# Second residual kept in place in a doubled z, and a new order of stages around both attentions

**Trace summary.** The page is one execution under the profiler, slowest core; times in us unless marked ns, Lnnn a source line. Parts: engine busy times, 40 slices in busy tenths (PEclk is TensorE's granted clock), DMA queues, the critical chain, the costliest instruction groups (busy, mean ns, idle before and its releaser), DMA issues. The chain is left out here.

```text
span 3350.8 us, 60124 instructions
## 1 busy us (share of the span) xinstructions
PE 2760.0 (82%) x22080; PEld 1891.8 (56%) x22080; DVE 2353.0 (70%) x5922; ACT 1489.5 (44%) x2625; POOL 1196.6 (36%) x1761
## 2 busy tenths in 40 slices
PE   0778888888888888888888888888888888888875
PEld 0456555565565665555665555565555566555553
DVE  5576777766777676777676777766777766677754
ACT  0334444444444344444344544444545444444444
POOL 2333333434333333333333433333433333433331
PEclk9988998888898888998888998888998888898987
DMA  3111110111110111110111110011111011111010
GB/s 108 44 43 43 44 41 10 41 42 44 44 41 16 35 42 44 44 41 21 30 43 43 44 43 24 26 44 42 45 44 33 16 44 42 44 44 27 19 41 5
DMA packets 125115, 128.44 MB, mean 38 GB/s; under 512 B 30484, under 2 KB 111768, under 8 KB 124568
## 3 DMA queue, kind: packets, MB, share of 16 engines
q1 hardware_dynamic: 100248, 74.22, 8.0%
q0 software_dynamic: 24576, 50.38, 5.8%
HBM read 18.85 MB, written 4.98 MB: 7 GB/s over the span
## 5 line engine op out<-in xcount | busy, mean ns | idle before, releaser
L805 ACT ACTIVATE probs<-scores 128x768 f32<-128x768 f32 x512 | 401.3, 812 | 270.1 <-PE scores L1547 235.7
L1471 PE MATMUL work<-w_k,xh 128*128 128x512 f16 x1024 | 304.9, 379 | 18.6 <-DVE arena L1101 18.6
L764 ACT ACTIVATE tanh_a<-work 128x512 f32<-128x512 f32 x256 | 152.8, 597 | 345.4 <-PE work L1471 343.6
L628 POOL TENSOR_TENSOR o_sb<-arena 128x512 f32<-128x512 f32 x128 | 134.3, 1049 | 443.5 <-DVE arena L1101 443.5
L1545 PE MATMUL scores<-arena 128*128 128x256 f16 (+1 forms) x1024 | 285.5, 286 | 5.4 <-DMA arena<-o_sb 5.3
L1546 PE MATMUL scores<-q,k 70*128 70x256 f16 (+3 forms) x1024 | 276.2, 286 | 0.0
L1522 PE MATMUL work<-ident,arena 128*128 128x128 f32 x1024 | 185.9, 325 | 105.1 <-DVE arena L1154 83.4
L694 POOL DMA_DIRECT2D q<-o_sb x128 | 69.5, 543 | 494.8 <-ACT o_sb L795 494.1
L1547 PE MATMUL scores<-mask,identb 128*128 128x128 bf16 x1024 | 238.2, 249 | 0.0
L1562 PE MATMUL pv<-vs,probs 128*128 128x65 f32 x1024 | 226.8, 308 | 3.5 <-ACT probs L805 3.5
L1564 PE MATMUL pv<-vs,probs 128*128 128x65 f32 x1024 | 226.4, 307 | 0.0
(11 more groups left out here) (327 smaller groups left out, 7375.2 us busy)
## 6 DMA issues: line engine op xcount, KB each, us to landing
arena<-arena SPq DMA_DIRECT2D x512, 64.0 KB, 2.5
arena<-o_sb POOLq DMA_DIRECT2D x512, 64.0 KB, 2.4
k<-arena SPq DMA_DIRECT2D x256, 64.0 KB, 2.5
q<-o_sb POOLq DMA_DIRECT2D x256, 64.0 KB, 2.2
x_load<-in_L_attn_x SPq DMA_DIRECT2D x32, 128.0 KB, 2.1
x_keep<-in_L_attn_x SPq DMA_DIRECT2D x32, 128.0 KB, 2.1
out<-x_keep SPq DMA_DIRECT2D x32, 128.0 KB, 1.8
arena<-in_L_attn_kconv_w SPq DMA_DIRECT2D x1, 2048.0 KB
```

What stands on the lines that cost most here:

```text
L628: pool.tensor_tensor(ksq[:, t, lo:lo + HALF], ks[:, t, lo:lo + HALF], ks[:, t, lo:lo + HALF], ALU.mult).then_inc(k_squared.sem, 1)
L764: act.activation(tanh_a[:, n % 2, :], bank[:], ACT.Tanh, scale=0.5).then_inc(tanh_kg.sem, 1)
L805: act.activation(probs[kept][:], score_banks[slot][:, :, 0:3 * P], ACT.Exp).then_inc(scores_read[slot], 1)
L1471: last = pe.matmul(out_ap, lhs(a, j), rhs(b, j), start=start and n == 0, stop=stop and n == total - 1)
```

**Starting point.**

- time, median of 3 (lowest): 3344.14 us (3343.49)
- profiled execution's own time, and its span: 3352.49 us, 3350.8 us
- TensorE matmul busy: 2760.0 us (82%)
- VectorE busy: 2353.0 us (70%)
- ScalarE busy: 1489.5 us (44%)
- GpSimd busy: 1196.6 us (36%)
- mean granted TensorE clock: 0.89

**Task.**

```python
x = x + _layernorm(_L0_attn_ref(_layernorm(x), ...))   # 16 heads of 64, forget gate, output gate
x = x + _layernorm(_L0_ffn_ref(_layernorm(x), ...))
# in _L0_attn_ref, causal; k and v go through a convolution of 4 taps:
q = group_rmsnorm(x @ Wq, qnw, H); k = group_rmsnorm(short_conv(x @ Wk, kconv_w), knw, H)
v = short_conv(x @ Wv, vconv_w)
out = softmax(q k^T * scale + decay) @ v
out = out / rms(out) * onw * silu(x @ Wg) @ Wo
# in _L0_ffn_ref (x is z in the kernel):
h = _rms(x, n1_w)
ao = attention(h), 16 heads of 8, @ wo.T
ao = ao.at[:, :, :M].set(0.0)                          # M = 32
x = x + ao                                             # x2 in the kernel
xf = _rms(x, n2_w)
moe = four experts of xf, weighted by a top-2 gate, first 32 columns 0
return x + moe
```

**Patch.**

`z` gets two buffers (the old one and the tile that was `x2`), one for each parity of the batch, and the residual, the experts' sum and the last norm are computed in it in place; ScalarE's copy of the first 32 columns goes. The stages are put in another order on every engine. The transposes of the padded q and k (`turn_pads`) go from between the gate logits and the transpose of `xf` to the end of the segment, behind the value projections; their copies go ahead of the copies of the turned y. All projections of q and k come ahead of pairs 4 to 7 of the second attention. VectorE does `residual_b` ahead of `finish`, `normalize_b` behind the last gate unit, `root_b` behind the first output copy of the first attention, `pads` ahead of the split of xfT, and `first_norm` late. The transposes of the first attention's k and q are mixed with the experts' layers.

```diff
@@ -42,14 +42,13 @@
 
 
 
-WORK = ([("A", "q00"), ("A", "k00"), ("A", "cum"), ("A", "k01"), ("A", "q01"), ("A", "k10"), ("C", "qk"), ("A", "q10"),
-         ("A", "k11"), ("A", "q11")]
+WORK = ([("A", "q00"), ("A", "k00"), ("A", "cum"), ("A", "k01"), ("A", "q01"), ("A", "k10"), ("A", "q10"), ("A", "k11"),
+         ("A", "q11"), ("C", "qk")]
         + [("A", n) for n in ("kT0", "qT0", "kT1", "qT1", "kT2", "qT2")]
         + [("B", "oB0"), ("B", "oB1"), ("A", "kT3"), ("A", "qT3"), ("B", "aT"), ("E", "down0"), ("E", "down1"),
            ("B", "wo0"), ("B", "wo1"),
-           ("A", "g00"), ("A", "g01"), ("A", "g10"), ("A", "g11"), ("X", "xT"), ("X", "gate_logits"), ("C", "kpT"), ("C", "qpT"),
-           ("B", "xfT"),
-           ("B", "route"), ("B", "e1a"), ("B", "e1b"), ("X", "v00"), ("X", "v01")])
+           ("A", "g00"), ("A", "g01"), ("A", "g10"), ("A", "g11"), ("X", "xT"), ("X", "gate_logits"),
+           ("B", "xfT"), ("B", "route"), ("B", "e1a"), ("B", "e1b"), ("X", "v00"), ("X", "v01"), ("C", "kpT"), ("C", "qpT")])
 
 SPARE = [("C", "attn_out"), ("B", "outB0"), ("C", "hT"), ("A", "v11"), ("B", "outB1"), ("C", "vv"), ("X", "v10")]
 ATTENTION = [("B", f"B{p}") for p in range(PAIRS)] + [("A", f"A{p}") for p in range(PAIRS)]
@@ -240,10 +239,10 @@
         rden = sb("rden", [P, TT, HB])
         ao = h[:].rearrange("p t (h d) -> p t h d", h=HB)
         aT = sb("aT", [P, T])
-        x2 = sb("x2", [P, TT, D])
+        x2s = [z, sb("x2", [P, TT, D])[:]]
         ss_f, t_f, rs_f = (sb(f"xf{i}", [P, TT]) for i in range(3))
         xf = sb("xf", [P, TT, D])
-        x2_sq = ex_out = xf
+        x2_sq = xf
         xfT = sb("xfT", [P, 2, T], F16)
         lg, ls, ex, pr, top = (sb(f"g{i}", [P, TT, NE]) for i in range(5))
         mx, es, er, tsum, trec = (sb(f"gs{i}", [P, TT]) for i in range(5))
@@ -326,7 +325,6 @@
         k_hi, k_lo = signal("k_hi", "C", 2), signal("k_lo", "C", 1)
         q_hi, q_lo = signal("q_hi", "C", 2), signal("q_lo", "C", 1)
         den_ready = signal("den_ready", "B", TT)
-        x2_head = signal("x2_head", "B", 1)
         x2_squared = signal("x2_squared", "B", 1)
         x2_summed = signal("x2_summed", "B", 1)
         x2_rms = signal("x2_rms", "B", 2)
@@ -709,8 +707,8 @@
 
             def square_x2(seg):
                 wait_used(pool, seg, [f"wo{t}" for t in range(TT)])
-                pool.wait_ge(x2_head.sem, seg.of(x2_head, 1))
-                pool.tensor_tensor(x2_sq[:], x2[:], x2[:], ALU.mult).then_inc(x2_squared.sem, 1)
+                x2 = x2s[seg.offset["B"] % 2]
+                pool.tensor_tensor(x2_sq[:], x2, x2, ALU.mult).then_inc(x2_squared.sem, 1)
                 pool.wait_ge(x2_summed.sem, seg.of(x2_summed, 1))
                 rsqrt(seg, x2_rms, 1, rs_f[:], ss_f[:], "xf", t_f[:])
 
@@ -724,9 +722,9 @@
                 rsqrt(seg, f_rstd, 1, rs_x[:], mv_f[:, :, 1], "ln", t_x[:])
 
             run(pool, square_k(0, 0), ("A", split_cum), ("C", rstd_o), ("C", rstd_b), square_k(0, 1), ("E", swiglu_lo),
-                ("C", square_b), ("C", weight_q), square_k(1, 0), ("C", norm_b), square_k(1, 1),
+                square_k(1, 0), square_k(1, 1), ("C", square_b), ("C", weight_q),
                 ("A", lambda s: stack_q(s, 0)), ("A", lambda s: stack_q(s, 1)), ("A", lambda s: stack_q(s, 2)),
-                ("A", lambda s: stack_q(s, 3)), ("X", rstd_a), ("E", rstd_f), ("B", square_x2),
+                ("A", lambda s: stack_q(s, 3)), ("C", norm_b), ("E", rstd_f), ("X", rstd_a), ("B", square_x2),
                 ("A", lambda s: square_o(s, 0)), ("A", lambda s: gate_o(s, 0)), ("A", lambda s: square_o(s, 1)),
                 ("A", lambda s: gate_o(s, 1)), ("B", route), ("A", lambda s: square_o(s, 2)), ("A", lambda s: gate_o(s, 2)))
 
@@ -821,11 +819,6 @@
                 act.wait_ge(out_stored.sem, seg.at("B", out_stored, 0))
                 act.wait_ge(x1_ready.sem, seg.at("B", x1_ready, 1))
                 act.activation(x1_keep[:], x1s[seg.offset["B"] % 2][:], ACT.Copy).then_inc(x1_copied.sem, 1)
-
-            def keep_head(seg):
-                act.wait_ge(z_ready.sem, seg.at("B", z_ready, TT))
-                act.wait_ge(f_norm.sem, seg.at("B", f_norm, 0))
-                act.activation(x2[:, :, 0:MUTE], z[:, :, 0:MUTE], ACT.Copy).then_inc(x2_head.sem, 1)
 
             def copy_hT(seg):
                 bank, _ = filled(seg, "hT")
@@ -932,17 +925,17 @@
                 return "A", lambda s: attention_a(s, steps)
 
             run(act, project_q("q00"), tanh_kg_of("k00"), attend_b(0, 1), tanh_kg_of("k01"), project_q("q01"), attend_b(2, 3),
-                ("C", copy_hT), tanh_kg_of("k10"), ("C", copy_qk), attend_b(4, 5), project_q("q10"),
-                ("B", lambda s: copy_outT_b(s, 0)), tanh_kg_of("k11"), project_q("q11"), attend_b(6, 7),
-                ("A", lambda s: tanh_of_v(s, 3)), ("E", fetch_gelu), gelu_of("e2a", h2a), gelu_of("e3a", h3a),
-                ("B", lambda s: copy_outT_b(s, 1)), gelu_of("e0", h0), gelu_of("e2b", h2b), ("C", copy_v), gelu_of("e3b", h3b),
-                turn("kT", k_turned, 0), turn("qT", q_turned, 0), gelu_of("e2c", h2c), ("E", fetch_exp),
-                turn("kT", k_turned, 1), turn("qT", q_turned, 1), turn("kT", k_turned, 2), turn("qT", q_turned, 2), attend_a(0),
+                tanh_kg_of("k10"), ("C", copy_hT), project_q("q10"), tanh_kg_of("k11"), project_q("q11"), attend_b(4, 5), ("C", copy_qk), ("B", lambda s: copy_outT_b(s, 0)),
+                attend_b(6, 7), ("E", fetch_gelu), gelu_of("e2a", h2a), gelu_of("e3a", h3a),
+                ("A", lambda s: tanh_of_v(s, 3)), ("B", lambda s: copy_outT_b(s, 1)), turn("kT", k_turned, 0),
+                gelu_of("e0", h0), turn("qT", q_turned, 0), gelu_of("e2b", h2b), ("C", copy_v), turn("kT", k_turned, 1),
+                gelu_of("e3b", h3b), turn("qT", q_turned, 1), gelu_of("e2c", h2c), ("E", fetch_exp), turn("kT", k_turned, 2),
+                turn("qT", q_turned, 2), attend_a(0),
                 turn("kT", k_turned, 3), attend_a(1), turn("qT", q_turned, 3), ("B", copy_aT), attend_a(2, 3),
-                ("B", keep_head), attend_a(4), tanh_kg_of("g00"), tanh_kg_of("g01"),
+                attend_a(4), tanh_kg_of("g00"), tanh_kg_of("g01"),
                 attend_a(5), tanh_kg_of("g10"), tanh_kg_of("g11"), ("X", copy_xT), attend_a(6),
-                ("X", gate), ("C", copy_k_pads), ("C", copy_q_pads), ("B", copy_xfT), attend_a(7), ("B", tanh_e1), ("B", route), ("B", hi_e1), ("B", keep),
-                v_unit(0), v_unit(1), v_unit(2), ("A", turned_y))
+                ("X", gate), ("B", copy_xfT), attend_a(7), ("B", tanh_e1), ("B", route), ("B", hi_e1), ("B", keep),
+                v_unit(0), v_unit(1), v_unit(2), ("C", copy_k_pads), ("C", copy_q_pads), ("A", turned_y))
 
 
         @block.vector
@@ -1233,10 +1226,9 @@
 
             def first_norm(seg):
 
-                x1 = x1s[seg.offset["C"] % 2]
-                dve.wait_ge(x2_head.sem, seg.at("C", x2_head, 0))
-                if "B" in seg.offset:
-                    wait_used(dve, seg, ["wo0", "wo1"])
+                x1, z = x1s[seg.offset["C"] % 2], x2s[seg.offset["C"] % 2]
+                if "E" in seg.offset:
+                    dve.wait_ge(out_ready.sem, seg.at("E", out_ready, 1))
                 for t in range(TT):
                     dve.tensor_scalar(z[:, t, :], x1[:, t, :], mv_b[:, t, 0:1], r_b[:, 0, t:t + 1],
                                       ALU.subtract, ALU.mult).then_inc(z_ready.sem, 1)
@@ -1282,11 +1274,11 @@
                                       ALU.mult).then_inc(work_freed[slot], 1)
 
             def residual_b(seg):
+                x2 = x2s[seg.offset["B"] % 2]
                 for t in range(TT):
                     bank, slot = filled(seg, f"wo{t}")
-                    dve.wait_ge(f_norm.sem, seg.at("B", f_norm, 0))
                     dve.wait_ge(z_ready.sem, seg.at("B", z_ready, TT))
-                    dve.tensor_tensor(x2[:, t, MUTE:], bank[:, 0:D - MUTE], z[:, t, MUTE:], ALU.add)\
+                    dve.tensor_tensor(x2[:, t, MUTE:], bank[:, 0:D - MUTE], x2[:, t, MUTE:], ALU.add)\
                        .then_inc(work_freed[slot], 1)
 
             def normalize_b(seg):
@@ -1294,7 +1286,7 @@
                 dve.tensor_reduce(ss_f[:], x2_sq[:], X, ALU.add).then_inc(x2_summed.sem, 1)
                 dve.wait_ge(x2_rms.sem, seg.of(x2_rms, 2))
                 for t in range(TT):
-                    dve.tensor_scalar(xf[:, t, :], x2[:, t, :], rs_f[:, t:t + 1], None, ALU.mult)\
+                    dve.tensor_scalar(xf[:, t, :], x2s[seg.offset["B"] % 2][:, t, :], rs_f[:, t:t + 1], None, ALU.mult)\
                        .then_inc(xf_ready.sem, 1)
 
             def split_xfT(seg):
@@ -1382,7 +1374,7 @@
                         bank, slot = banks[t][:2]
                         if e > 0:
                             dve.wait_ge(mixed.sem, seg.of(mixed, (e - 1) * TT + t + 1))
-                        acc = x2[:, t, MUTE:]
```

(44 more changed lines are left out.)

**Outcome.** Faster: a run takes 3.7% less time than it did.

The changed kernel takes 3218.55 us (median of 4 runs, 3217.6 to 3220.22), beside 3344.06 us for the kernel before: a ratio of 0.9626, 95% interval 0.9607 to 0.9645, or 125.5 us less. One of the four runs of the kernel before took 3657.3 us, the other three 3343.49 to 3344.14 us; the ratio goes by these three. The profiled execution took 3219.43 us, its span is 3217.7 us, its mean granted clock 0.913 after 0.89.

The account below looks back on a forecast made before the run. TensorE sets the pace only between waits: 6.9 + 1.5 - 2.0 - 1.5 - 1.3 = 3.6 us gained in a period, 115 us over 32 batches, so 3229 us, range 3120 to 3320 us.

Parts of the forecast that it names:

- all three waits go, 6.9 us: Behind the first attention: TensorE's stand-stills of 2.29, 2.39 and 2.24 us vanish, freeing up to 6.9 us in a period.
- The residual no longer stands behind the last norm: On VectorE: the residual no longer follows the last norm, which waits 2.05 us for GpSimd; TensorE's 2.29 us bank wait goes.
- the low clock gives back 1.5 us: Behind the second wait, 7.76 us of matmuls run at half speed; at most 3.9 us regained, 1.5 counted.
- 4.8 us are given back: Per period, new costs: 2.0 us at the score banks, 1.5 us at the router, 1.3 us for waits that only move.
- hold up the score banks for 2 us: Two pad copies, about 1 us each, ahead of the copies of the turned y delay the score banks about 2 us.
- the router for 1.5 us: Pads and gates ahead of the split of xfT, on which the router waits, cost about 1.5 us in a period.
- waits that move: About 1.3 us in a period set aside for waits that only change place.
- the late square root: On VectorE: the late square root falls where the engine has idle time; no size given.

**Why the prediction was right in its time, and where its parts were not.**

The forecast was 3229 us (3120 to 3320) and faster by over 2%; measured were 3218.55 us, 3.7% less than the kernel before. It rested on one reading: behind the first attention TensorE stood still three times in a period, 6.9 us together, and its clock then fell to half; the change acts on all three. The reading was right, and the time came out near; but the waits did not go where the forecast had them go, and the two sums below agree in part by luck. The forecast had 6.9 us of waits freed and 4.8 given back, 2.1 net, and 1.5 us for the clock: 3.6 us in a period. Measured were 1.8 us of waits and 2.7 us of faster matmuls, 4.5 us. Counted for all 32 batches, as the forecast counted, that would be 144 us; the first and last segments gain less, and the whole gained 125.5 us beside the 115 forecast.

**The main cause.** TensorE stands still less in the stretch behind the first attention (4.71 us of 6.92), and fewer of its matmuls run at half clock: it spends 15.75% of the time there and not 22.2%. The period falls from 100.05 to 95.54 us, 1.8 us of it waits and 2.7 us matmuls that run faster. The part that costs most when it alone is undone is the late pads, the padded q and k that are no longer split, turned and copied in this stretch: with them put back early the kernel took 3260.95 us, 42 us more than the changed one. With the order ahead of the first attention put back alone it took 3234.79 us, 16 us more, and with both put back 3281.13 us, 63 us more. The other 62 us lie between this last kernel and the one with the doubled z alone (3343.16 us), and 47 of them are one stage of VectorE: the normalization of x2 ahead of the second pair of gate units took 3327.72 us, behind it 3281.13 us.

**The parts are not independent.** The 47 us were measured with the pads early and the old order ahead of the first attention. In the changed kernel, with VectorE's whole old order of the tail (last norm, residual, input norm, normalization of x2), the time was 3217.26 us: nothing lost. Its stretch held waits of 0.51 and 2.50 us, where the kernel of 3327.72 us had 4.49 and 2.24 us. Whether the late pads or the order ahead of the first attention makes the tail's order needless is not shown, as the two were not separated there.

**Step: all three waits go, 6.9 us.** Two went (2.29 and 2.24 us to nothing), one fell from 2.39 to 0.92 us, but a wait of 3.79 us ahead of the gate logits came, which the forecast did not name. VectorE makes the low part of xT only behind the normalization of x2, and that takes 4.03 us there. With the low part of xT made first, the kernel took 3220.66 us: the wait then stood ahead of the transpose of `xf`, 4.1 us long.

**Step: the residual no longer stands behind the last norm.** It was counted with a third of the 6.9 us. The doubled z alone gave 3343.16 us (0.2%). With GpSimd's root for the last norm made ahead of that for the input norm, and VectorE's order as before, the kernel took 3331.57 us: the wait for the residual's banks fell from 2.29 to 0.36 us, and the next one grew from 2.39 to 3.67 us. Putting the residual ahead of the last norm on top of it gave 3324.81 us, 7 us that are not clear of the noise, and left that next wait at 3.66 us. So it was GpSimd's order that removed this wait, and the first of three waits in a row was not worth its length.

**Step: the low clock gives back 1.5 us.** The mechanism was right, the term too small: TensorE's busy time in a period fell by 2.7 us with the same matmuls. One reason is that the clock had also been low behind the first wait (0.57 over 4 us with 3.88 us of matmuls), which the forecast did not count, and behind the second it stayed at 0.50 for 13 us in the period that was read, and not for 10. But the clock does not pay by itself: with the low part of xT made first, the half-clock share fell further, to 14.0%, and the time was 3220.66 us, the same within the noise, since the stand-still rose by as much as the matmuls fell (0.8 us).

**Step: 4.8 us are given back.** The copies of the pads at the segment's end were to hold up the score banks for 2 us, and the pads in front of the split of xfT the router for 1.5 us; 1.3 us more were set aside for waits that move. The first two are not in the trace: its timeline shows no wait at the first scores of the next segment and none at the router. What the end shows is 1.49 us ahead of the pads' transposes for the value units, where 0.89 us stood ahead of the turned y before. The amount given back was about right, 3.79 + 0.92 + 0.6 = 5.3 us, but by luck, as nearly all of it stood elsewhere.

**Left out: the part ahead of the first attention.** It got no term, and the late square root in it was to fall where VectorE is idle. With this part undone the kernel took 3234.79 us, so it gave 16 us (0.5%).

**Why one stage was worth 47 us.** The kernels with the normalization of x2 ahead of and behind the second gate units have nearly the same stand-still in the stretch (6.73 and 6.51 us) and periods of 99.2 and 97.4 us. Of the 1.8 us, 0.4 are waits and 1.4 are faster matmuls. In the first, the low clock comes after a wait of 4.49 us, and some 14.8 us of matmuls run in it; in the second it comes while TensorE stands still, and 9.6 and 11 us of matmuls run in it by turns. Over a whole period the matmuls at half clock are 18.5 and 15.4 us, and half of the difference, 1.5 us, is nearly the 1.4 us. So it mattered where the low clock lay, under work or under a wait.

**What stays open.** No kernel was run with the late pads alone on the kernel before, nor with the late pads, VectorE's old tail and the old order ahead of the first attention together. So it is not known how much the late pads would have gained alone.

**What to carry to other kernels.**

Where an engine stands still several times in a row behind the same slower chain, removing the first stand-still can move it to the next; take away what lies in the chain, here transposes and copies that nothing needs before the next segment, and put it elsewhere in the period (here the new place cost 0.6 us of waiting). When parts of a change are undone one at a time and cost less than the whole, build it up from the other side as well: a part that costs nothing when it alone is undone can still be worth much in a kernel without the others. Count a gap twice, once for its length and once for the matmuls that run at the slow clock behind it, and only where no other engine's chain ends it.

**What the runs showed of the hardware.**

VectorE's scalar operations from SBUF to SBUF stood still beside GpSimd's products. In the changed kernel, the normalization on VectorE and what GpSimd did meanwhile:

```profile
1548.84 4.03 DVE L1289 TENSOR_SCALAR xf<-x,xf 128x128 f32<-128x128 f32 x2 [1.08 <-POOL xf L597]
```
```profile
1548.77 1.90 POOL L642 TENSOR_TENSOR arena<-o_sb 128x1024 f32<-128x1024 f32 x1
1550.62 2.17 POOL L654 TENSOR_TENSOR arena<-o_sb,arena 128x1024 f32<-128x1024 f32 x1
```

VectorE's two end at 1552.87 us, GpSimd's second at 1552.79 us. Over the run the two operations take 1.91 and 2.20 us each; in the kernel before, the second took 0.27 us:

```profile
L1297 DVE TENSOR_SCALAR xf<-x,xf x46: 274/1094/1912, 614.0 to 2817.0; 128x128 f32<-128x128 f32 x46
```
```profile
L1289 DVE TENSOR_SCALAR xf<-x,xf x24: 1909/2054/2205, 784.2 to 2888.8; 128x128 f32<-128x128 f32 x24
```

GpSimd's second product needs the gate units. With them ahead of the normalization it is ready to run and blocks the second operation too; with VectorE's old order of the tail in the changed kernel, the pair took 2.10 us and the product waited 1.94 us. So the new order itself costs VectorE 1.9 us in a period, 61 us over 32 batches, which covers the 51 us by which it is busier; with the old order of the tail in the changed kernel, VectorE's busy time was 2361.7 us and not 2404.1. VectorE's two end with GpSimd's two, to within 0.1 us. This agrees with the Trainium skill, "SBUF — State Buffer", section "Who interferes with whom": VectorE in a mode that uses both of its ports and GpSimd share one pair of ports, and the one that issues second is blocked for the other's whole instruction.

The granted clock fell to 0.50 behind single stand-stills of 2.2 to 4.5 us in these kernels, and did not fall behind lone waits of 0.2 to 1.5 us elsewhere in the period. Length alone did not decide: in the changed kernel it stayed at 1.00 behind a wait of 2.15 us and fell to 0.50 behind one of 2.20 us that ended 5.45 us later, and in the kernel before it fell behind one of 2.16 us.
